# Prefix layer norm by a square root on ScalarE and a reciprocal on VectorE, in batches of 1 to 4 tiles, with the second x transposes ahead of the first Q

## What was changed

The inverse root of a prefix batch is now ScalarE's `Sqrt` of variance plus eps (eps is a new column of the constants) and VectorE's `reciprocal`, then the product with the tile's weight, and the bias: three steps of VectorE instead of eleven. The batches hold 1, 1, 2, 2, 3, 3, 4, 4, 4 and 2 tiles; the last is the segment's first two chunks, whose statistics stood behind the prefix before. Only the first and the last batch do their steps on their own; the others do them between the statistics of the next batch. ScalarE's first instruction is a `Sqrt` of a cell that VectorE has set to 1. The second chunk's transposes, and the copy of their result, stand ahead of the first chunk's Q.

```diff
-    BN = [1, 1, 2, 4, 4, 4, 4, 2, 2]
+    BN = [1, 1, 2, 2, 3, 3, 4, 4, 4, 2]
...
             j, nb = B0[b], BN[b]
             k = 4 * (b % 2)
             cs, ct = slice(k, k + nb), slice(j, j + nb)
-            if n == 0:
-                after_step()
-                i = v.tensor_scalar(vE[:, cs], var_of(k, nb), EPS, None, ALU.add)
-            else:
-                v.wait_ge(d_nw, 10 * b + n)
             if n == 1:
-                i = v.tensor_scalar(nY.bitcast(I32)[:, cs], vE.bitcast(I32)[:, cs], 1, -1,
-                                    ALU.logical_shift_right, ALU.bitwise_xor)
+                v.wait_ge(a_rs, b + 1)
+                v.reciprocal(nY[:, cs], vE[:, cs]).then_inc(d_nw, 1)
             if n == 2:
-                i = v.tensor_scalar(nY.bitcast(I32)[:, cs], nY.bitcast(I32)[:, cs], MAGIC + 1,
-                                    None, ALU.add)
-            if n in (3, 6):
-                i = v.tensor_tensor(nT[:, cs], nY[:, cs], nY[:, cs], ALU.mult)
-            if n in (4, 7):
-                i = v.scalar_tensor_tensor(nT[:, cs], nT[:, cs], -0.5, vE[:, cs],
-                                           ALU.mult, ALU.mult)
-            if n in (5, 8):
-                i = v.scalar_tensor_tensor(nY[:, cs], nT[:, cs], 1.5, nY[:, cs],
-                                           ALU.add, ALU.mult)
-            if n == 9:
-                i = v.tensor_tensor(scA[:, ct], nY[:, cs], cS[:, C_SQ + j:C_SQ + j + nb], ALU.mult)
-            if n < 10:
-                i.then_inc(d_nw, 1)
-            else:
+                v.wait_ge(d_nw, 2 * b + 1)
+                v.tensor_tensor(scA[:, ct], nY[:, cs], cS[:, C_SQ + j:C_SQ + j + nb],
+                                ALU.mult).then_inc(d_nw, 1)
+            if n == 3:
+                v.wait_ge(d_nw, 2 * b + 2)
                 v.scalar_tensor_tensor(biA[:, ct], mean_of(k, nb), -1.0, scA[:, ct],
                                        ALU.mult, ALU.mult).then_inc(d_xs, nb)
+        v.memset(warm[:, :], 1.0).then_inc(d_wm, 1)
         for b in range(len(BN)):
-            n = 0 if b >= 4 else 11
+            n = 1 if b >= 2 else 4
             for k in range(BN[b]):
                 jt, kk = B0[b] + k, 4 * (b % 2) + k
                 pr = jt // 2
-                if jt == 0:
-                    v.wait_ge(l_x0, 16)
-                elif jt == 1 or jt % 2 == 0:
-                    v.wait_ge(l_xp[pr], 16)
-                src = xpb[pr][:, 1024 * (jt % 2):1024 * (jt % 2) + 1024]
+                if jt >= NPT:
+                    v.wait_ge(l_xs[jt - NPT], 16)
+                    src = xg[jt - NPT]
+                else:
+                    if jt == 0:
+                        v.wait_ge(l_x0, 16)
+                    elif jt == 1 or jt % 2 == 0:
+                        v.wait_ge(l_xp[pr], 16)
+                    src = xpb[pr][:, 1024 * (jt % 2):1024 * (jt % 2) + 1024]
...
-                step(v.bn_aggr(mv[:, 2 * kk:2 * kk + 2], bnst[:, 12 * kk:12 * kk + 12]))
-                if n < 11:
+                i = v.bn_aggr(mv[:, 2 * kk:2 * kk + 2], bnst[:, 12 * kk:12 * kk + 12])
+                if k == BN[b] - 1:
+                    i.then_inc(d_ve, 1)
+                if n < 4:
                     scale_step(b - 1, n)
                     n += 1
...
-            if b < 3 or b == len(BN) - 1:
-                for n in range(11):
+            if b == 0 or b == len(BN) - 1:
+                for n in range(1, 4):
                     scale_step(b, n)
...
-        v.wait_ge(l_xs[0], 16)
-        bn(xg[0], 8)
-        v.wait_ge(l_xs[1], 16)
-        bn(xg[1], 9)
-        after_step()
-        step(v.tensor_scalar(vE[:, 8:10], var_of(8, 2), EPS, None, ALU.add))
-        rsqrt(slice(8, 10))
-        step(v.tensor_copy(scA[:, NPT:NPT + 2], nY[:, 8:10]))
-        v.scalar_tensor_tensor(biA[:, NPT:NPT + 2], mean_of(8, 2), -1.0, nY[:, 8:10],
-                               ALU.mult, ALU.mult).then_inc(d_ln, 2)
...
-        a.wait_ge(l_cst, 16)
-        a.activation(warm[:, :], cS[:, 0:1], AF.Identity, bias=cS[:, 0:1], scale=cS[:, 0:1])
-        j = 0
-        for nb in BN:
+        a.wait_ge(d_wm, 1)
+        a.activation(warm[:, :], warm[:, :], AF.Sqrt)
+        for b in range(len(BN)):
+            j, nb, k = B0[b], BN[b], 4 * (b % 2)
+            a.wait_ge(d_ve, b + 1)
+            if b == 0:
+                a.wait_ge(l_cst, 16)
+            a.activation(vE[:, k:k + nb].unsqueeze(2),
+                         mv[:, 2 * k:2 * (k + nb)].rearrange("p (t two) -> p t two", two=2)[:, :, 1:2],
+                         AF.Sqrt, bias=cS[:, C_E:C_E + 1]).then_inc(a_rs, 1)
+            if j >= NPT:
+                continue
             a.wait_ge(d_xs, j + nb)
-            for k in range(nb):
-                jt = j + k
+            for jt in range(j, j + nb):
                 pr = jt // 2
                 a.activation(XH(jt, 0, 1024),
...
         xT(0)
         xnorm(1)
 
+        xT(1)
         Q(0, 0)
         Q(0, 1)
-        xT(1)
         KT(0)
...
         V(0, 0)
         V(0, 1)
+        xT(1)
         Q(0, 0)
         Q(0, 1)
-        xT(1)
         KT(0)
```

More of the change, by code:

```diff
@@ L30 @@
 NGF = 4
-C_SQ, C_SUM, C_KD, C_EPS, C_BQ, C_BK, C_B1, C_TRI, C_ID = 0, 26, 27, 28, 29, 37, 45, 77, 205
+C_SQ, C_SUM, C_KD, C_EPS, C_BQ, C_BK, C_B1, C_E, C_TRI, C_ID = 0, 26, 27, 28, 29, 37, 45, 77, 78, 206
 NCC = C_ID + 64
@@ L85, in build_nc @@
     vE = SB("vE", [128, 10], F32)
+    d_wm = SEM("warm_ready")
     nY = SB("nY", [128, 10], F32)
@@ L209, in build_nc @@
     d_ch = SEM("dve_chain")
-    d_nw = SEM("newton_step")
+    d_nw = SEM("scale_step")
+    d_ve = SEM("variances")
     d_xs = SEM("prefix_stats")
@@ L221, in build_nc @@
     d_z, d_u, d_w, d_o = SEM("z_evicted"), SEM("u_step"), SEM("w_step"), SEM("out_ready")
+    a_rs = SEM("root_ready")
     a_xh = SEM("prefix_tiles")
@@ L450, in dve_prog @@
                 after_step()
-                step(v.bn_aggr(mv[:, 2 * kk:2 * kk + 2], bnst[:, 12 * kk:12 * kk + 12]))
-                if n < 11:
+                i = v.bn_aggr(mv[:, 2 * kk:2 * kk + 2], bnst[:, 12 * kk:12 * kk + 12])
+                if k == BN[b] - 1:
+                    i.then_inc(d_ve, 1)
+                if n < 4:
                     scale_step(b - 1, n)
                     n += 1
-            while n < 11:
+            while n < 4:
                 scale_step(b - 1, n)
@@ L663, in xnorm @@
         def xnorm(c):
-            a.wait_ge(d_ln, c + 1)
+            if c < 2:
+                a.wait_ge(d_xs, NPT + 2)
+            else:
+                a.wait_ge(d_ln, c - 1)
             if c >= 1:
@@ L749, in act_prog @@
                              ).then_inc(a_xh, 1)
-            j += nb
         a.wait_ge(p_m, 1)
@@ L1233, in core_inputs @@
         kd.astype(f32), eps.astype(f32), colT(inputs["L0_attn_bq"], NDM),
-        colT(inputs["L0_attn_bk"], NDM), colT(inputs["L0_ffn_b1"], NDH), tri, ident], axis=1)
+        colT(inputs["L0_attn_bk"], NDM), colT(inputs["L0_ffn_b1"], NDH),
+        np.full((128, 1), EPS, f32), tri, ident], axis=1)
     m = dict(shared if shared is not None else shared_inputs(inputs))
```

## What the kernel has to compute

```python
xn = layernorm(x)                                  # x: 2 x 8192 x 1024, per token, eps 1e-5
Q, K, V = xn@Wq + bq, xn@Wk + bk, xn@Wv + bv       # 16 heads of 64
scores = Q @ K.T / 8 * mask                        # mask[i, j] = 0.99**(i-j) for j <= i, else 0
retained = scores @ V
G = sigmoid(xn@Wg + bg)
s = (layernorm(retained)*gamma + beta) * G @ Wo + bo
g = silu(gelu(xn@w1 + b1) @ w2 + b2)
out = x + s * g
```

## Baseline

| | |
|---|---|
| time, median of 3 runs | 911.38 us (910.09 to 943.17) |
| profiled execution, its own time | 910.55 us |
| its span on the slowest core | 909.0 us |
| TensorE matmul busy | 868.8 us, 96% |
| VectorE / ScalarE busy | 409.6 us, 45% / 317.4 us, 35% |
| statistics of one prefix tile on VectorE | two of about 0.68 us and one of 0.21 us |
| longest waits of TensorE up to 160 us | 23.7 us in 4 waits, for ScalarE's normalised tile |
| granted TensorE clock, 25 to 36 us / 36 to 40 us / 44 us on | 0.66 / 0.50 / 1.00 |

### Its profile

How to read it: one execution, slowest core, us unless ns; L and a number is a source line. 1 busy time by engine, 2 the same in 40 slices (tenths; PEclk the granted TensorE clock), 3 DMA queues, 4 the chain that set the end, 5 groups by cost and what they waited for, 6 DMA issues and landing times.

```text
span 909.0 us, 16077 instructions; the slowest of 8 cores (905.2 to 909.0 us)
## 1 busy us (share of the span) xinstructions
PE 868.8 (96%) x5893; PEld 468.3 (52%) x5980; DVE 409.6 (45%) x848; ACT 317.4 (35%) x502; POOL 129.2 (14%) x79
## 2 busy tenths in 40 slices
PE   3699999999999999999999999999999999999997
PEld 1366466666666666666644444444444444444443
DVE  4953457777777777777620044100331013400143
ACT  1461124544455555544543310332004421144100
POOL 0002002334433333433330000000000000000000
PEclk9699999999999999999999999999999999999999
DMA  8994997433334444333298233200341003310132
GB/s 269 333 178 74 165 232 149 115 94 94 94 94 100 110 109 103 94 87 79 65 330 277 116 105 105 70 0 1 106 126 47 1 15 124 104 35 1 36 105 93
DMA packets 24557, 100.80 MB, mean 111 GB/s; under 512 B 2720, under 2 KB 2848, under 8 KB 19872
## 3 DMA queue, kind: packets, MB, share of 16 engines
q1 hardware_dynamic: 21168, 69.88, 23.8%
q0 software_dynamic: 3312, 29.89, 17.7%
HBM read 110.76 MB, written 31.46 MB: 156 GB/s over the span
## 4 chain that ended last, share of the span: by engine, by line
PE 90%; DMA 3%; DVE 3%; issue 2%; ACT 1%; POOL 0%; DVEq 0%; SPq 0%; ACTq 0%; POOLq 0%
PE ring L831 55%; PE psc L831 17%; PE pR L831 16%; DMA W<-w1b 3%; PE ring L1016 1%; DMA HB<-xpre 1%; DVE bnst L442 1%; PE ring L973 1%; PE ring L901 1%; DVE bnst L446 1%; ACT AB L681 0%; POOL AB L349 0%; ACT xnT L672 0%; DVE mv L451 0%; DVE bnst L368 0%
## 5 line engine op out<-in xcount | busy, mean ns | idle before, releaser
L831 PE MATMUL ring<-xnT,W 128*128 128x128 bf16 (+1 forms) x1777 | 227.8, 287 | 1.2 <-DMA W<-w1b 0.5
L831 PEld LDWEIGHTS ring<-xnT,W 128*128 128x128 bf16 x1792 | 133.6, 98 | 91.5 <-issue 0.9
L734 ACT ACTIVATE HB<-ring,cS 128x512 bf16<-128x512 f32 x128 | 87.9, 687 | 128.6 <-PE ring L831 128.6
L651 DVE TENSOR_TENSOR EB<-psc,EB 128x512 f32<-128x512 f32 x16 | 11.1, 692 | 266.8 <-PE psc L831 266.8
L831 PE MATMUL ring<-W,xnT 128*128 128x512 bf16 x506 | 117.4, 379 | 2.8 <-ACT xnT L672 2.5
L826 ACT ACTIVATE EB<-EB 128x512 f32<-128x512 f32 x32 | 20.1, 630 | 204.3 <-DVE EB L651 204.3
L831 PEld LDWEIGHTS ring<-W,xnT 128*128 128x128 bf16 x512 | 49.1, 98 | 59.1 <-issue 3.4
L681 ACT ACTIVATE AB<-ring,cS 128x128 bf16<-128x128 f32 x128 | 36.5, 368 | 98.1 <-PE ring L831 97.4
L831 PE MATMUL ring<-WGO,xnT 128*128 128x512 bf16 x243 | 59.8, 379 | 0.7
L831 PE MATMUL pR<-AB,HB 128*128 128x512 bf16 x251 | 57.6, 379 | 0.3
L831 PE MATMUL psc<-WGO,HB 128*128 128x512 bf16 x251 | 57.4, 379 | 0.3
(11 more groups left out here) (159 smaller groups left out, 1042.6 us busy)
## 6 DMA issues: line engine op xcount, KB each, us to landing
HB<-xseg SPq DMA_DIRECT2D x16, 512.0 KB, 4.5
w2b<-w POOLq DMA_DIRECT2D x8, 1024.0 KB, 8.7
EB<-xseg SPq DMA_DIRECT2D x32, 256.0 KB, 3.5
EB<-s_scr SPq DMA_DIRECT2D x32, 256.0 KB, 3.7
out<-EB SPq DMA_DIRECT2D x32, 256.0 KB, 2.1
w1b<-w POOLq DMA_DIRECT2D x6, 1024.0 KB, 8.8
W<-w1b SPq DMA_DIRECT2D x1, 6144.0 KB, 24.5
AB<-xpre SPq DMA_DIRECT2D x4, 1024.0 KB, 16.7
```

The lines of the kernel that those rows point to most:

```text
L651: v.tensor_tensor(z, bank[4 + q % 4], b2S[:, c0:c0 + 512], ALU.add).then_inc(d_z, 1)
L734: a.activation(HB[:, 512 * lt:512 * lt + 512], ring[hslot(k)][:, :], AF.Gelu, bias=cS[:, C_B1 + lt:C_B1 + lt + 1]).then_inc(a_h, 1)
L831: return t.matmul(o, l, r, start=start, stop=stop, skip_group_check=True)
```

## Forecast, written ahead of the run

TensorE was taken to set the time from the first matmul on, except ahead of 36.4 us, where it starves for the scale. Sum: 911.4 - 13 - 1 = 897.4 us; predicted 897.5 us, range 894 to 903.

## Timing with the edit

Faster: a run takes 1.4% less time than it did.

The changed kernel takes 898.62 us (median of five runs), against 910.50 us for the kernel before in the same runs: ratio 0.9864, 95% interval 0.9849 to 0.9879, that is 1.2 to 1.5% faster. One of the five runs took 1072.47 us, with the cores of one die at a granted clock of 0.81, and the ratio leaves such runs out. In two of the other four a single core ended at 897.1 and 899.0 us, the other seven between 893.1 and 894.9; why is open.

A forecast was written before the change was run, and what follows sets the result against it.

The forecast's parts named there:

- The path of the scale: Prefix, ahead of 36.4 us: TensorE starves for the scale; ScalarE waited 10.04 us for tile 4's bias.
- the nine steps per batch: Prefix batches: root, reciprocal and product replace nine dependent Newton steps; no size of its own.
- the steps off the front of the queue: VectorE's queue in the prefix: the two-tile batch's steps no longer stand at its front; no size of its own.
- The size: Prefix's first pass: tile 23 ends at about 63 to 64 instead of 76.43 us, 12.5 to 13.5 us won.
- Gaps of 1 to 2 us: TensorE at tiles 4 and 6: expected waits, because VectorE waits in order for ScalarE's root.
- The early first product: Start of the prefix: TensorE's first product at about 12 us, where tile 0's products started at 13.34.
- Cold tiles: Start of the prefix: two cold tiles until 18.6 us; a clock falling in gaps costs 1.6 us per cold tile.
- It reaches the end: Later stages: fed by TensorE and by weight loads that have room, so the prefix's gain should reach the end.
- The chunks' statistics: VectorE's later queue: taking out the first two chunks' statistics removes the 1.07 us stall at 96.10.
- The moved transposes: Behind V: aimed at the 1.60 us at 133.98, but wait for V's eviction, K copies start later: about zero.
- The strongest way to a slower end: Prefix batches: two table loads of 1.28 us each, tile 23 near 88, kernel near 923 us; slower given 0.03.

## Looking back

### Why the prediction was right

The main cause of the measured gain is that nine dependent VectorE steps per batch, those up to the inverse root, gave way to one root on ScalarE and one reciprocal (the prediction counts the product among the new steps; it was there before). With this and the batches as before, the second pass over the prefix tiles starts 10.3 us earlier (64.7 instead of 75.0 us, medians over the cores), and that kernel took 898.71 us, 0.9874 of before. It has the chunks' statistics and transposes as changed, which act behind that point (0.6 us in all), and puts the steps of two early batches between the next statistics, as the change does; no run separates this last part from the root. The new batch sizes alone, with Newton, gave 2.4 us and 908.01 us. The sum, 12.7 us, is what the whole change measured (62.3 us).

**The path of the scale.** VectorE's timeline of the kernel before, from the steps of tiles 2 and 3 to those of tiles 4 to 7. (Its first three batches and its last do the steps on their own, not the first four; those of tiles 4 to 7 already stand between statistics.)

```profile
19.64 0.17 DVE L405 TENSOR_SCALAR vE<-mv 128x2 f32<-128x2 f32 x1
...
22.32 0.16 DVE L427 SCALAR_TENSOR_TENSOR biA<-mv,scA 128x2 f32<-128x2 f32 x1
22.42 0.69 DVE L442 BATCH_NORM_STATS2 bnst<-AB 128x6 f32<-128x512 f32 x1
...
28.22 0.21 DVE L451 BATCH_NORM_AGGREGATE mv<-bnst 128x2 f32<-128x12 f32 x1
28.35 0.67 DVE L442 BATCH_NORM_STATS2 bnst<-AB 128x6 f32<-128x512 f32 x1
29.12 0.17 DVE L405 TENSOR_SCALAR vE<-mv 128x4 f32<-128x4 f32 x1
29.20 0.69 DVE L446 BATCH_NORM_STATS2 bnst<-AB 128x6 f32<-128x512 f32 x1
29.80 0.15 DVE L409 TENSOR_SCALAR nY<-vE 128x4 int32<-128x4 int32 x1
...
34.74 0.14 DVE L427 SCALAR_TENSOR_TENSOR biA<-mv,scA 128x4 f32<-128x4 f32 x1
```

Between two steps of 0.15 us stands a statistic of 0.69 us, so the eleven steps last from 28.43, where the last variance is there, to 34.88; meanwhile VectorE is full, ScalarE has nothing to normalise, and TensorE stands idle for 6.90 us and then runs at the lower clock. That is one half. The other is the front: the eleven steps of tiles 2 and 3 hold VectorE from 19.64 to 22.48, and no statistic runs in these 2.8 us; tiles 0 and 1 do the same before. With root and reciprocal in the batches of before, both are shorter:

```profile
15.74 0.69 DVE L436 BATCH_NORM_STATS2 bnst<-AB 128x6 f32<-128x512 f32 x1
...
21.94 0.21 DVE L445 BATCH_NORM_AGGREGATE mv<-bnst 128x2 f32<-128x12 f32 x1
...
24.03 0.14 DVE L416 SCALAR_TENSOR_TENSOR biA<-mv,scA 128x4 f32<-128x4 f32 x1
```

From the first tile's first statistic to tile 4's VectorE took 15.1 us before and 10.0 here, 5.0 less; from the last variance of tiles 4 to 7 to their bias 6.46 us and 1.84, 4.6 less (medians over the cores). The prediction named both, the nine steps per batch and the steps off the front of the queue, without a number for either. After the whole change the same way, for the batch of tiles 4 and 5:

```profile
20.09 0.21 DVE L445 BATCH_NORM_AGGREGATE mv<-bnst 128x2 f32<-128x12 f32 x1
20.22 0.67 DVE L436 BATCH_NORM_STATS2 bnst<-AB 128x6 f32<-128x512 f32 x1
21.96 0.17 DVE L409 RECIPROCAL nY<-vE 128x2 f32<-128x2 f32 x1 [1.08 <-ACT vE L733]
22.05 0.67 DVE L440 BATCH_NORM_STATS2 bnst<-AB 128x6 f32<-128x512 f32 x1
22.64 0.14 DVE L412 TENSOR_TENSOR scA<-nY,cS 128x2 f32<-128x2 f32 x1
22.82 0.21 DVE L445 BATCH_NORM_AGGREGATE mv<-bnst 128x2 f32<-128x12 f32 x1
22.95 0.14 DVE L416 SCALAR_TENSOR_TENSOR biA<-mv,scA 128x2 f32<-128x2 f32 x1
```

From 20.30 to 23.09 it is 2.8 us, of which 1.08 us is VectorE's wait for the root, which stands behind ScalarE's tiles. VectorE waits, and it pays: what counts is when the scale is there.

**The size: 12.5 to 13.5 us by the end of the prefix's first pass.** Measured 12.7 by the medians (13.4 between the slowest cores). That the time came within 1.2 us of the forecast 897.5 is partly luck: 14 us were forecast in all, a typical core gained 12.8, and the times differ by 11.9. In the prefix, too, the forecast was off in ways that offset each other. Gaps of 1 to 2 us were expected at tiles 4 and 6, where TensorE waited at most 0.37 and 0.69 us on any core. A gap of up to 3.69 us ahead of tile 1 was not foreseen: its scale steps stand behind the first statistic of tile 2 in VectorE's queue, and that one waited 1.93 us for its load. The early first product (9.3 to 12.1 us) bought nothing, since tile 1 came at 15.2 to 16.6 us on every core.

**Cold tiles.** The forecast gave two tiles at the lower clock, 1.6 us each. On every core tile 0 was one, and one or two of tiles 1 to 3 were wholly or partly so. Of the 12.7 us about 9.3 are idle time and 3.4 are matmuls that ran faster: on the two profiled cores the stretch from 30 to 40 us has a granted clock of 0.57 before, most of it at the lower of two levels, and 1.00 after. The first four matmuls of tile 4 took 1.76 us on all eight cores before, behind gaps of 5.80 to 7.00 us, and 0.97 us on all eight after, behind gaps of 0.37 us or none. This agrees with the Trainium skill, "TensorE: Matmul & The Clock Gate", section "Part 1: The HAM clock gate (the "warmup" mystery)", which names a 1.2 GHz state of an idle array and a 2.4 GHz state of a busy one.

**It reaches the end.** The forecast was that all later stages follow TensorE and that the weight loads have room. In six kernels whose first gate product starts anywhere between 122.2 and 136.2 us, the rest takes 770.8 to 771.4 us (medians over the cores). So at most 0.6 us is given back; what that is stays open.

**The chunks' statistics: 1 us.** Right. Before, they and their eleven scale steps stood in VectorE's queue ahead of the instruction (94.67) that the state product waited for:

```profile
88.91 0.69 DVE L368 BATCH_NORM_STATS2 bnst<-HB 128x6 f32<-128x512 f32 x1
...
94.67 1.28 DVE L511 SCALAR_TENSOR_TENSOR EB<-HB,mcol,pR 128x1024 bf16<-128x1024 bf16 x1
```

The 1.07 us wait is gone, and with the transposes at their old place the stretch from the second pass to the first gate product takes 59.97 us, against 61.20 before.

**The moved transposes: about zero.** They cost 0.65 us. With them at their old place that stretch was 59.97 us, with the move 60.62; the kernel without the move took 896.13 us. The prediction named both waits that replaced the 1.60 us one (V's eviction and the K copies, 0.95 and 1.12 us), but not that their sum is larger.

**The strongest way to a slower end did not come: a table load in every batch.** In the prefix there is one table load, ahead of the first root, and none between root and Identity. The Trainium skill, "ScalarE: Activation LUTs", section "Table sets: the hidden batching unit", says why: cheap functions such as identity stand in every set. The trace agrees, also in that the sigmoid at 126.50 us needed a load of its own, 1.28 us, that the kernel before did not have there; TensorE waits for it nowhere.

**Steps that nothing waits for cost too.** With eight idle steps per batch put back behind the bias, the second pass starts 3.5 us later than after the change (65.8 us), and the kernel took 899.62 us. With Newton in the same batches it started at 72.6 us. So of the 12.7 us 2.4 belong to the batch sizes, 3.5 come back with steps that hold up the next statistics, and 6.8 stay although VectorE has as many steps as with Newton. The 6.8 are not the shorter wait for the scale alone, since the steps of the early batches stand elsewhere than with Newton: from the first statistic to tile 4's VectorE took 12.0 us with the idle steps and 15.1 with Newton. Nor is it shown whether the 3.5 come from the idle steps' own time or from their waiting for one another. This split was not in the prediction.

### What to carry to other kernels

When an engine in front of the bottleneck looks full, look for chains of small dependent steps. Woven into its bulk work, each step costs a piece of that work in latency; standing alone, the chain holds up the bulk work behind it. Here each was worth about half, and the shorter chain more (10.3 us) than other batches (2.4). Move a step to an otherwise idle engine even if the first engine then waits for it, as long as the result comes earlier. And when work is moved ahead to remove a wait, write down what it waits for in the new place: here a wait of 1.60 us became two of 0.95 and 1.12.

### What the runs showed of the hardware

Short gaps can cost more than themselves, but the length of the gap alone did not decide it. With the eight idle steps, tile 2 came behind gaps of 0.92 and 0.93 us on four cores, and its first four matmuls took 1.76 us there, at the lower clock; behind 0.98 and 1.08 us on two others they took 0.97. On one core tile 2 took 0.97 behind 2.57 us, and the tile after it, with no gap ahead, 1.78. Over all cores 1.9 us more idle time came with 1.7 us more matmul time than after the change (medians).

Dependent VectorE steps of 128x1 to 128x4 elements took 0.13 to 0.18 us each. Standing alone they started about 0.26 us apart (eleven from 19.64 to 22.48 us); between statistics of 512 columns eleven took 6.45 us.
